# Layer-2 blocks mixed into layer 1's rows, W folded into the gate weights, and packed gate tiles, in a two-layer gated graph network

## What was changed

Each letter of `PHASES` is again one block; E is a block above the diagonal loaded again for layer 2 alone. `EARLY` names row, chunk and accumulator pair of each E: 18 of the 28 now stand among layer 1's rows 3 to 7, and the other ten, with the last H, form a ninth phase in which all eight rows of layer 2 close. Layer 2's sums, `h` and the turned `h` stay in SBUF; for these the ring goes from 14 to 10 slots. `x` and `h` are multiplied by the blocks directly, and `W` goes into the input half of the gate weights once (`fold_weights`), so `x @ W` and `h @ W2` go away, while layer 1's `h` is turned instead. The gates' matmuls use 64 output columns each (half a bank's partitions), for n also half the rows, and the element-wise steps of a row take one instruction on 128 partitions where there were two on 64. All engines follow one list of steps, ordered by a model of PE's time.

```diff
-RING = 14
-PASS_1 = ["OOOOOOOD", "OOOHOOODS", "OOOHOSODS", "OOSHOSODS", "OSOHSOSDS", "OSOHSSSDS", "OSSHSSSDS", "SSHSSSSDS"]
-PASS_2 = [0, 7, 1, 6, 2, 5, 3, 4]
-LAST_HELD_AT = 4
...
+RING = 10
+PHASES = ["OOOOOOOD", "OOHOOOODS", "OOHOSOODS", "OSHOSEOEODS", "OSHSOESEODS", "OSHSESEOSEEDS", "OSHSESESESEDS",
+          "ESHSESESESEDSES", "EEEEEEEEEEH"]
+EARLY = [[], [], [],
+         [(0, 1, "rz"), (0, 2, "rz")],
+         [(1, 2, "rz"), (1, 3, "rz")],
+         [(0, 3, "rz"), (0, 4, "rz"), (2, 3, "n"), (2, 4, "n")],
+         [(1, 4, "rz"), (1, 5, "rz"), (3, 4, "n"), (3, 5, "n")],
+         [(0, 5, "open"), (2, 5, "rz"), (2, 6, "rz"), (4, 5, "n"), (4, 6, "n"), (0, 6, "rz")],
+         [(1, 6, "open"), (3, 6, "shared"), (1, 7, "open"), (3, 7, "shared"), (5, 6, "open"), (5, 7, "open"),
+          (0, 7, "shared"), (2, 7, "open"), (4, 7, "shared"), (6, 7, "open")]]
+LAST_H = "shared"
+QUARTER, SHARED_QUARTER, GATES_LENGTH = 1.72, 3.43, 2.6
+SUM_LENGTH = (2.0, 3.4)
...
+    steps = []
+    for g in groups:
+        if not g.closing:
+            steps.append((ends[NQ * (g.last_w + 1)], NQ * (g.last_w + 1), FLUSH, g))
+    gates_free = turn_free = 0.0
+    for row in rows:
+        end = ends[row.end]
+        if row.layer == 0:
+            steps.append((ends[row.open_end], row.open_end, OPEN, row))
+        steps.append((end, row.end, ROW_SUM, row))
+        n, g = boundary(max(end + SUM_LENGTH[row.layer], gates_free))
+        gates_free = g + 9.0
+        before = rows[row.index - (1 if row.layer == 0 else 2)] if row.index else None
+        steps.append((0.0 if before is None else ends[min(before.end + (12 if row.layer == 0 else 8), len(ends) - 1)], None, V_COPY, row))
+        steps.append((g, n, GATES, row))
+        for step, after in ((SIGMOID, 1.0), (PRE_TANH, 1.9), (TANH, 3.5), (MIX, 4.2), (RELU, 6.3)):
+            steps.append((g + after, None, step, row))
+        n, t = boundary(max(g + 7.6, turn_free))
+        turn_free = t + 1.0
+        steps.append((t, n, TURN, row))
+        if row.layer == 0:
+            steps.append((t + 0.5, None, KEEP, row))
+        else:
...
+        hr = sb("hr", [P, NB, KT, D])
+        part = sb("part", [P, NB, HALF])
...
+        pairs = {"open": open_acc, "shared": shared_acc, "rz": [r_acc, z_acc], "n": [ni_acc, nh_acc]}
...
+            def side_copy(g):
+                act.wait_ge(quarter_used, NQ * (g.last_w + 1))
+                if g.index:
+                    act.wait_ge(group_summed, 2 * g.index)
+                for h in range(2):
+                    act.activation(side[own(h), :], pairs[g.pair][h][own(1 - h), :], ACT.Copy).then_inc(side_kept, 1)
...
+            def copy_v(row):
+                if row.index > 1:
+                    act.wait_ge(gates_ready, 3 * (row.index - 1))
+                if row.layer:
+                    act.wait_ge(h_ready, row.q + 1)
+                else:
+                    act.wait_ge(x_keep_loaded, 16 * (row.q + 1))
+                for h in range(2):
+                    act.activation(gate_in[D:P, row.index % 2, cols(h)], v_of(row)[own(h), :], ACT.Copy).then_inc(v_copied, 1)
...
+            def close(row):
+                g = groups[row.group]
+                dve.wait_ge(quarter_used, row.end)
+                dve.wait_ge(gates_ready, 3 * (row.index - 1))
+                if row.q:
+                    dve.wait_ge(partial_saved, 2 * row.q)
+                for h in range(2):
+                    then_next(dve.tensor_tensor(closing[own(h), :], pairs[g.pair][h][own(h), :], part[own(h), row.q, :], ALU.add))
+                for h in range(2):
+                    dve.wait_ge(side_kept, 2 * g.index + h + 1)
+                    dve.tensor_tensor(gate_in[0:D, row.index % 2, cols(h)], closing[own(h), :], side[own(h), :],
+                                      ALU.add).then_inc(group_summed, 1)
+            def pre_tanh(row):
...
+                then_next(dve.scalar_tensor_tensor(out=work[:, :], in0=nh_acc[:, :], scalar=bias[:, row.layer, 5:6],
+                                                   in1=r_gate[:, :], op0=ALU.add, op1=ALU.mult))
+                dve.tensor_tensor(work[:, :], ni_acc[:, :], work[:, :], ALU.add).then_inc(pre_ready, 1)
...
+            def center(row):
+                n = row.index - NB
+                pool.wait_ge(mean_ready, n + 1)
+                then_next(pool.tensor_scalar(stats[:, 1, :], stats[:, 0, :], 1.0 / D, None, ALU.mult))
+                then_next(pool.tensor_tensor(summed[:, :, :], summed[:, :, :], spread(stats[:, 1, :]), ALU.subtract))
+                pool.tensor_tensor(squared[:, :, :], summed[:, :, :], summed[:, :, :], ALU.mult).then_inc(squares_ready, 1)
...
+            def fold_weights():
+                pe.wait_ge(w_loaded, 16 * W_LOADS)
+                for l in range(2):
+                    done = pe.matmul(ni_acc[0:D, l * 3 * D:(l + 1) * 3 * D], w_mid[:, l, :], wih[:, l, :], start=True, stop=True)
+                done.then_inc(folded, 1)
+            def layer_quarter(b, k, acc, rows_of):
                 first, last = b.first and k == 0, b.last and k == NQ - 1
                 for h in range(2):
                     for t in range(TQ):
+                        done = pe.matmul(acc[h][own(t), :], rows_of[:, b.chunk, TQ * k + t, :], tile_of(b, k, t, h),
...
+            def group_starts(b):
+                g = groups[b.group]
+                if g.before is not None:
+                    pe.wait_ge(group_summed, 2 * (g.before + 1))
+                n_gated = gated[0]
+                if g.pair == "rz":
+                    pe.wait_ge(z_gate_ready, n_gated)
+                if g.pair == "n":
+                    pe.wait_ge(hr_ready, n_gated)
+                if g.pair == "open":
+                    pe.wait_ge(open_summed, 2 * sum(row.layer == 0 and row.open_end <= NQ * b.w for row in rows))
+                if g.pair == "shared":
+                    pe.wait_ge(m_ready, 2 * (NB - 1))
+                    pe.wait_ge(partial_saved, 2 * (NB - 1))
...
             def gates(row):
+                g_in = gate_in[:, row.index % 2, :]
+                weights = w_gate[:, row.layer, :]
+                i = row.index
+                if i == 0:
+                    pe.wait_ge(weights_ready, 1)
+                pe.wait_ge(v_copied, 2 * (i + 1))
+                if row.layer:
+                    pe.wait_ge(group_summed, 2 * (row.group + 1))
+                else:
+                    if i:
+                        pe.wait_ge(m_ready, 2 * i)
+                    else:
+                        pe.wait_ge(open_summed, 2)
+                    for pair in ("rz", "n"):
+                        before = groups_before(pair, row.end // NQ)
+                        if before:
+                            pe.wait_ge(group_summed, 2 * (before[-1] + 1))
+                if i:
+                    pe.wait_ge(hr_ready, min(i, NB))
+                for h in range(2):
+                    done = pe.matmul(r_acc[own(h), :], weights[:, 0:D], g_in[:, cols(h)], start=True, stop=True)
+                done.then_inc(gates_ready, 1)
+                for h in range(2):
+                    pe.matmul(ni_acc[own(h), :], weights[0:D, 2 * D:3 * D], g_in[0:D, cols(h)], start=True, stop=True)
+                    done = pe.matmul(nh_acc[own(h), :], weights[D:P, 2 * D:3 * D], g_in[D:P, cols(h)], start=True, stop=True)
+                done.then_inc(gates_ready, 1)
+                if i > NB:
+                    pe.wait_ge(h_taken, i - NB)
+                for h in range(2):
+                    done = pe.matmul(z_acc[own(h), :], weights[:, D:2 * D], g_in[:, cols(h)], start=True, stop=True)
+                done.then_inc(gates_ready, 1)
+                gated[0] += 1
+            def turn(row):
...
+                source = (fresh[:, :] if row.layer else h_keep[:, row.q, :]).rearrange("f (p j) -> f j p", j=JH)
+                bank = turned_bank(row)
+                for j in range(JH):
+                    done = pe.transpose(bank[:, j * P:(j + 1) * P], source[:, j, :], ident[:, :])
+                done.then_inc(h_turned, 1)
```

More of the change, by code:

```diff
@@ L19 @@
 TQ = KT // NQ
+JH = KT // 2
 EPS = 1e-5
-RING = 14
-PASS_1 = ["OOOOOOOD", "OOOHOOODS", "OOOHOSODS", "OOSHOSODS", "OSOHSOSDS", "OSOHSSSDS", "OSSHSSSDS", "SSHSSSSDS"]
-PASS_2 = [0, 7, 1, 6, 2, 5, 3, 4]
-LAST_HELD_AT = 4
[L31 to L65, removed]
@@ new lines, with make_schedule, boundary @@
+LAST_H = "shared"
+QUARTER, SHARED_QUARTER, GATES_LENGTH = 1.72, 3.43, 2.6
+SUM_LENGTH = (2.0, 3.4)
+(FLUSH, OPEN, ROW_SUM, V_COPY, GATES, SIGMOID, PRE_TANH, TANH, MIX, RELU, TURN, KEEP, NORM, SCALE) = range(14)
+Block = namedtuple("Block", "w kind row chunk first last group load")
+Group = namedtuple("Group", "index row pair chunks last_w closing before")
+Row = namedtuple("Row", "index layer q end open_end group")
+def make_schedule():
+    places = []
+    for phase, order in enumerate(PHASES):
+        chunk = {"O": phase + 1, "D": phase, "S": 0, "H": phase - 1}
```

(247 more changed lines are left out.)

414 lines of the change are left out of this document (146 added, 268 removed).

## The computation

```python
def _ggc(x, adj, W, wih, whh, bih, bhh):
    m = adj @ (x @ W)
    gi = m @ wih.T + bih
    gh = x @ whh.T + bhh
    i_r, i_z, i_n = jnp.split(gi, 3, axis=-1)
    h_r, h_z, h_n = jnp.split(gh, 3, axis=-1)
    r = jax.nn.sigmoid(i_r + h_r)
    z = jax.nn.sigmoid(i_z + h_z)
    n = jnp.tanh(i_n + r * h_n)
    return (1.0 - z) * n + z * x
h = jax.nn.relu(_ggc(x, adj, W1, wih1, whh1, bih1, bhh1))
u = jax.nn.relu(_ggc(h, adj, W2, wih2, whh2, bih2, bhh2))
out = _layernorm(x + u, axis=-1)      # eps 1e-5, no weights
```

## Where the time went without the edit

| | before |
|---|---|
| time, median of 3 | 1108.97 us (1106.87 to 1110.72) |
| the profiled execution's own time | 1111.19 us, span 1109.4 us |
| PE busy | 1010.1 us (91%) |
| DVE, ACT, POOL busy | 201.2, 109.4, 55.8 us |
| HBM read, mean rate | 396.59 MB, 363 GB/s |
| chain that ended last | PE 69%, DMA 23%, DVE 3% |

### One profiled run, no edit

How to read it: one execution, slowest core, us unless ns; L and a number is a source line. 1 busy time by engine, 2 the same in 40 slices (tenths; PEclk the granted TensorE clock), 3 DMA queues, 4 the chain that set the end, 5 groups by cost and what they waited for, 6 DMA issues and landing times.

```text
span 1109.4 us, 10329 instructions
## 1 busy us (share of the span) xinstructions
PE 1010.1 (91%) x4544; PEld 358.8 (32%) x4544; DVE 201.2 (18%) x306; ACT 109.4 (10%) x174; POOL 55.8 (5%) x99
## 2 busy tenths in 40 slices
PE   4997998999999999999999999999999697896972
PEld 3432323333333333333333333333333232332321
DVE  0000200200200200300020002000202235443334
ACT  0000200100100200200020001000201011111111
POOL 3000000000000000000000000000000111101110
PEclk8899999999999999999999999999999899897996
DMA  8999999999999999999787967697799999999970
GB/s 240 375 421 421 408 422 421 409 420 421 404 421 420 408 422 421 411 365 414 269 319 275 417 246 250 231 423 292 294 409 408 390 391 405 390 395 395 393 306 9
DMA packets 58782, 403.58 MB, mean 364 GB/s; under 512 B 7393, under 2 KB 7473, under 8 KB 11633
## 3 DMA queue, kind: packets, MB, share of 16 engines
q1 hardware_dynamic: 53712, 388.01, 88.3%
q0 software_dynamic: 5024, 14.90, 4.0%
HBM read 396.59 MB, written 6.29 MB: 363 GB/s over the span
## 4 chain that ended last, share of the span: by engine, by line
PE 69%; DMA 23%; DVE 3%; SPq 2%; issue 1%; POOL 1%; ACT 0%; POOLq 0%; DVEq 0%
PE shared_acc L474 33%; DMA ring<-adj_t 18%; PE open_acc L465 18%; PE shared_acc L465 6%; PE n_acc L465 5%; PE rz_acc L521 3%; DMA part<-part_rows 2%; DMA held<-adj_t 2%; PE n_acc L522 2%; PE rz_acc L449 1%; SPq L188 1%; POOL stats L422 1%; SPq L176 1%; PE rz_acc L536 1%; SPq L193 1%
## 5 line engine op out<-in xcount | busy, mean ns | idle before, releaser
L474 PE MATMUL shared_acc<-ring,yz 128*64 128x512 f32 x1792 | 389.0, 592 | 2.7 <-DVE gate_in L314 1.4
L465 PE MATMUL open_acc<-ring,yz 128*64 128x512 f32 x1312 | 301.3, 607 | 21.4 <-DMA ring<-adj_t 19.3
L474 PEld LDWEIGHTS shared_acc<-ring,yz 128*64 128x64 f32 x1792 | 129.8, 137 | 255.8 <-issue 255.5
L465 PEld LDWEIGHTS open_acc<-ring,yz 128*64 128x64 f32 x1312 | 92.3, 139 | 215.1 <-issue 182.2
L465 PE MATMUL shared_acc<-ring,yz 128*64 128x512 f32 x480 | 106.8, 598 | 2.8 <-DMA ring<-adj_t 2.8
L299 DVE TENSOR_TENSOR gate_in<-open_acc,work 64x512 f32<-64x512 f32 x24 | 15.4, 677 | 420.8 <-ACT work L226 420.8
L521 PE MATMUL rz_acc<-gate_in,w_rz 128*128 128x512 f32 x64 | 39.9, 710 | 34.3 <-DVE gate_in L314 24.2
L465 PE MATMUL open_acc<-held,yz 128*64 128x512 f32 x256 | 57.9, 595 | 4.5 <-DMA held<-adj_t 4.5
L465 PE MATMUL n_acc<-held,yz 128*64 128x512 f32 x256 | 56.3, 592 | 0.0
L465 PEld LDWEIGHTS shared_acc<-ring,yz 128*64 128x64 f32 x480 | 33.5, 137 | 70.2 <-issue 65.3
L226 ACT ACTIVATE work<-open_acc 64x512 f32<-64x512 f32 x24 | 12.9, 588 | 379.9 <-PE open_acc L465 379.9
(11 more groups left out here) (59 smaller groups left out, 329.7 us busy)
## 6 DMA issues: line engine op xcount, KB each, us to landing
ring<-adj_t SPq DMA_DIRECT2D x336, 1024.0 KB, 25.7
held<-adj_t SPq DMA_DIRECT2D x32, 1024.0 KB, 21.5
held<-x_t SPq DMA_DIRECT2D x8, 256.0 KB, 20.1
gate_in<-x_t POOLq DMA_DIRECT2D x8, 256.0 KB, 9.4
h_rows<-fresh POOLq DMA_DIRECT2D x8, 256.0 KB, 6.6
part_rows<-part POOLq DMA_DIRECT2D x8, 256.0 KB, 6.4
gate_in<-h_rows POOLq DMA_DIRECT2D x8, 256.0 KB, 7.7
x_row<-x POOLq DMA_DIRECT2D x8, 256.0 KB, 9.4
```

Of the source, the lines that this page charges most:

```text
L465: done = pe.matmul(acc[h][t * D:(t + 1) * D, :], yz[:, b.chunk, TQ * k + t, z * D:(z + 1) * D], tile_of(b, k, t, h), start=first, stop=last)
L474: done = pe.matmul(shared_acc[h][z * D:(z + 1) * D, :], yz[:, b.chunk, TQ * k + t, z * D:(z + 1) * D], tile_of(b, k, t, h), start=first, s ...
```

## Timing with the edit

The kernel now needs 5.1% less time.

The changed kernel takes 1052.11 us (median; 1051.14 to 1052.85), the kernel before 1109.3 us in the same comparison: a ratio of 0.9486, with a 95% interval from 0.9467 to 0.9506. The forecast of 1023 us was 29 us too low; the range, 998 to 1055 us, holds the time.

What follows compares the result with a forecast made beforehand. The prediction took PE (layer 1's later rows) and the loads (layer 2) to bound the kernel in turn. It summed 883 + 56 + 12 + 32 + 25 = 1008, plus some 15 us of stalls, to 1023 us, range 998 to 1055.

Steps and rivals of the forecast that it cites:

- the mixing: Layers 1 and 2: 18 of the second loads go where DMA has room, with PE's layer-2 work beside them.
- its floor: PE over the whole kernel: 883 us of block products, plus 3.5 us a row for gates and turn, 56 in all.
- 417 GB/s: DMA's floor: 92 blocks of four 1 MB transfers, 386 MB, take 925 us at this rate.
- 883 us of blocks: PE, both layers: all 128 block products are 4096 matmul records, at 464 records in 100 us.
- 56 of gates and turns: PE, 16 rows: three gate rounds of 0.86 us and a turn of about one round more, 3.5 us a row.
- 12 at the start: Kernel start: the first transfers cost PE about 12 us.
- 32 idle in rows 0 to 2: Rows 0 to 2, mostly O blocks: 10.0 us loading against 6.9 of PE leave PE about 32 us idle.
- 15 us of stalls in the closing rows: Ninth phase: all eight rows close through one set of gate banks, some 15 us of stalls.
- half of its two-step chains: Behind the last block's matmuls: the end of 30 us loses half of these chains, leaving about 25 us.
- The feared side: 16 gates and new groups: PE waits for VectorE and ScalarE, ten slots hold too little; some 6 us a row, about 1115 us.

## Looking back

### Why the prediction held, and where its sum was off

**The direction and the range held, but not by the reason given first.** The prediction's argument was the mixing: 18 of the 28 second loads go where the DMA engines idle. The mixing does that, but nets nothing. With everything else of the change and all 28 loads behind layer 1 (the unmixed form), the kernel takes 1050.75 us; with the mixing it takes 1052.11. **The measured gain of 57 us comes from the rest of the change**: in the main from the round trips of `h` and of layer 2's sums through memory, which are gone (20 us, by a run with these alone cut), from less PE work in layer 1 (about 12 us by what a row's work was measured to cost), and from faster loads at the start (some 10 us, read from the traces).

**Where the 57 us lie.** Between the kernel before and the unmixed form, the spans differ by 60.5 us (the profiled execution of the kernel before, 1111.19 us, lay above its medians): layer 1's last sum comes 27.6 us sooner (787.8 to 760.2 us), the stretch from there to the last block matmul is 24.9 us shorter (291.5 to 266.6), and the end behind it 8.0 us shorter (30.1 to 22.1).

- *Less PE work in layer 1.* The products with W and the gates took PE 62.9 us before, the gates and turns 30.6 us in the unmixed form. When every gate matmul of layer 1 was issued twice there, 20.6 us of work, the time rose by 15.8 us: row 1's sum came no later, but from row 2's to row 7's each row's sum fell 2.6 us further behind, the whole of what was added to a row. So from row 2 on layer 1 is as long as PE's work. The unmixed form's lead over the kernel before grows there by 2.1 us a row, which is near the PE work saved per row (an estimate from busy times: 2.0 us of `h @ W2` and 0.6 of gates, less 0.7 for a turn), and from row 1's sum to row 7's by about 12 us, the round trips left out. The prediction had the smaller work in its floor (56 us for all 16 rows) but never said that it was a gain by itself.
- *The round trips.* With these alone cut to one of 64 partitions (layer 2 then works on old values in the others), the kernel before took 1087.72 us instead of 1107.4. By the spans 5.0 us of this lie in layer 1, 15.7 in the stretch to the last block matmul and 1.5 in the end. Its layer 2 was already bound by the loads; 5.83 MB on the Pool queue took 8.7% of the DMA engines' time between 800 and 1000 us, and with the round trips cut these were 2.94 MB and 3.8%, and the mean rate rose from 397 to 421 GB/s. The Trainium skill bears on this in "DMA: Bandwidth & Descriptors" (Issuing engines are not separate DMA queues): transfers started from different engines run on the same 16 DMA engines and interleave. The trace agrees: a second queue gave no second bandwidth. The prediction took 417 GB/s for the loads after, which is the rate of a stretch before; the stretches after show 417 to 421, so that rate was right, but the gain in it was not told as one.
- *The loads at the start.* By row 1's sum the unmixed form already leads by 13.6 us (192.7 to 179.1 us), of which the round trips explain 3.5. The tables of the first 35 us, of the kernel before and of the unmixed form (their last two figures are the DMA share and GB/s), show where the other 10 us lie:

```profile
0.00:35.00 35.00, 20.15 (x80) 11.60 (x80) 0.00 (x0) 2.97 (x4) 10.82 (x28) 0.85 0.91 241
```

```profile
0.00:35.00 35.00, 21.93 (x84) 5.84 (x84) 0.00 (x0) 3.02 (x4) 5.59 (x17) 1.00 0.96 379
```

The kernel before loads `x` turned, for `x @ W`, into 64 partitions, and moves 8.4 MB in this time; the unmixed form loads `x` by rows into 128 partitions and moves 13.3. The 4.8 MB between them are some 12 us at 417 GB/s (an estimate). No run changed these loads alone.
- *What stays.* About 9 us of layer 2 and 6.5 us of the end were not isolated. The kernel before made its gates wait 34.4 us in all for VectorE's sums, and the unmixed form has no such wait, though it waits 58.6 us for the ring's loads where the kernel before waited 23.4; that this is the rest is argued, not shown.

**The sum up to the last block was right, its terms less so.** 883 us of blocks, 56 of gates and turns, 12 at the start and 32 idle in rows 0 to 2 make 983 us up to the last block, and 15 us of stalls in the closing rows 998. Measured: 995.0 us. But PE was busy for 946.0 of them, against 939 forecast with all 16 rows' gates, of which only 13 rows' were made by then; and it was idle for 49.0, against 59: 38.2 us for loads and the first rows, and 10.8 for the z bank and for results in layer 2's closing rows. That these errors cancel is luck. With two output tiles, which take the z bank's waits away, the last block matmul ends at 983.8 us.

**The step that failed is the end.** The prediction took the end of the kernel before, 30 us behind one last row, let it lose half of its two-step chains and put 25 us; it measured 54.6 us, and that difference is the whole miss. For one last row the estimate was fair: in the unmixed form, where one row is left, the end is 22.1 us. But in the new order all eight rows of layer 2 close in the last 140 us (the first makes its gates at 911 us), while each row's result needs the one z bank and the one output tile. Four rows were still to be taken out when the block matmuls were done, at 998.3, 1014.7, 1027.6 and 1040.5 us: no single row's chain, but a queue, with a round of 13 to 16 us. The order of steps was the larger part of it: a row's variance, scaling and store stood behind the next row's gates, and that next row waited for the store. Moving that one step ahead of the next row's gates gave 1031.72 us, and two output tiles, each with its own statistics, gave 1026.75. In the unmixed form, where most rows come 20 us apart or more, two tiles gave 1051.17, that is nothing.

So the mixing is worth 24 us (1051.17 against 1026.75, both with two tiles), and one output tile with the late store took just that away.

**The feared side.** The prediction's way to the other side was that waits for VectorE and ScalarE and the smaller ring bring 6 us a row back (for 16 rows on 1023 us that is 1119, not the 1115 it gives). They did not. PE waited 31.2 us for the ring after (29.2 and 2.0), against 23.4 us before (19.3, 2.8 and 1.3); with the mixing the stretch from 400 to 600 us shows PE busy all of the time. For VectorE and ScalarE it waited 36.4 us (15.1, 19.2 and 2.1), but all save 2.1 of it in the closing rows of layer 2, so this fear was right in one place: the queue at the end.

### What to carry to other kernels

When work is moved forward so that all rows finish together, the end is no longer the chain of one row but a queue, and its price is rows left times the round of whatever they share: walk one round through every buffer that has a single copy, and through the fixed order of each engine's steps. "Double-buffer for performance" stands among the Best Practices of the Trainium skill's "Trainium Kernel Development and Optimization"; it stands there for overlapping DMA with compute, and here a second output tile (2 KB a partition) was worth 25 us where rows crowded and nothing where they did not. And where a change bundles several things, ask of each what it is worth alone: the one that names the change here was worth nothing net as it stood, while the transfers and matmuls that went away or grew lighter with it made most of the gain, and some 16 us of it are still without a shown cause.

### What the runs showed of the hardware that was not expected

Beside a saturated stream of 1 MB loads the 256 KB round trips of the kernel before cost more than their bytes. Cutting them lowered the Pool queue's bytes between 800 and 1000 us by 2.89 MB (5.83 to 2.94), while the ring moved 7.72 MB more (73.36 to 81.08): at the same DMA share of 1.01, the engines moved 6% more in all. The kernel before shows where the rate goes (the last two figures are the DMA share and GB/s):

```profile
835.00:841.00 6.00, 6.00 (x30) 2.01 (x28) 0.00 (x0) 0.00 (x0) 0.53 (x1) 1.00 1.02 426
...
843.00:845.00 2.00, 2.00 (x12) 0.68 (x10) 0.00 (x0) 0.00 (x0) 0.00 (x0) 1.00 1.02 279
```

The store of a sum was issued at 831.6 us, and the rate stayed at 420 to 426 GB/s; the load of that sum back into 64 partitions was issued at 838.2 us, and between 843 and 845 us the engines moved 279 GB/s at the same DMA share. With the round trips cut, five loads of `x` rows and five stores of results, also of 256 KB, still stood among the loads at 421 GB/s. So the size alone is not the cause. Those ten go to or from 128 partitions; the loads back go to 64, and so do the loads of turned `x` at the start of the kernel before, where it moved 203 GB/s between 20 and 25 us and 202 between 25 and 30 us at a DMA share of 1.02 and 1.05. That the 64 partitions are the cause is argued from this: no run changed them alone.

TensorE's granted clock in the last 55 us was 0.58 of 2.4 GHz on average, near the lower level of 1.2 GHz. A z gate's round took 1.08 us at 944 and at 999 us, at a granted clock of 1.00 and 0.99, each behind a wait of 2.1 to 2.2 us. It took 1.98 us at 965 us, behind a wait of 6.5 us and at 0.53, and again at 1015 and 1028 us, at 0.50 and 0.54, in the queue that left PE busy 17.1 of the last 55 us. So the queue also made its own matmuls slower.
